# A transformer block on eight cores: softmax inverses through a score bank and DRAM, multiplied in later, and other score groups

## The chip, the cores and the metric

The kernel runs on the 8 cores of one Trainium2 chip. Each core computes 2 of the 16 sequences and exchanges nothing with the others. The metric is the device time in microseconds of the slowest core. The time before is 455.07 us, the median of three runs (453.51 to 456.64).

A core has five engines with queues of their own: PE (TensorE, matmuls), DVE (VectorE), ACT (ScalarE), POOL (GpSimd) and SP (SyncE, which here only issues DMAs). Each works through its instructions strictly in order, and they meet at semaphores.

## What is computed

Sixteen sequences of 512 tokens with 128 features pass a "macaron" block in float32, cut here to what matters:

```python
x = x + 0.5 * ffn(layernorm(x))     # 32 experts, top 8, and a shared expert
x = x + attn(layernorm(x))
x = x + 0.5 * ffn(layernorm(x))

# attn, 16 heads of 64:
q, k, v = split(x @ W_qkv); q, k = rotary(q), rotary(k)
scores  = where(tril, q @ k.T / 8, NEG_INF)
weights = softmax(scores)
out     = (weights @ v).reshape(batch, seq, 1024) @ W_out
```

The change concerns the attention in the middle, and there the division of softmax by its row sum.

## The kernel before

**Stages.** A first feed-forward layer (34 steps of two experts), an attention over 16 head pairs (8 pairs of heads in each of the core's two sequences), and a second feed-forward layer. The attention proper runs from about 136 to 359 us of the span. A head pair is called m, its two heads e = 0, 1. There is no scheduler: each engine's order is written out by hand in a function `head_pair(m)` of its own, one for each of PE, ACT, POOL and DVE.

**What PE does in head_pair(m).** It works on three pairs at once: it projects q and k of pair m+2 (`project`), makes the scores of pair m+1 (`scores`, 128 queries by up to 512 keys a block), transposes the exponentials of pair m (`transposes`, six units; units 0 and 1 are 128 x 512) and multiplies them by v (`attend`, into `misc_ps`). The order before is: project q; transpose unit 0; scores group 0; **inverse_t**; unit 1; `in_attention` (in every fourth pair the output projection of four pairs, `out_burst`; in others a small part of the second layernorm or of the routing); project k; unit 2; scores group 1; unit 3; the values of four pairs ahead while there are any; unit 4; scores group 2; unit 5; attend.

**Score groups.** The blocks of query rows are 3, 2, 1, 0 and reach over 512, 384, 256 and 128 keys (causal). They are made in three groups, (3,), (2,), (1, 0), so of 512, 384 and 256 + 128 columns. Groups alternate between two pairs of PSUM banks, `gate_ps` and `up_ps`, one bank of each for each head; `s_bank` picks them. `maxima` (DVE) takes the row maxima of a group, `exps` (ACT) the exponentials and with them the row sums.

**The inverse.** `inverse(m)` on DVE takes the reciprocal of the row sums: 128 x 8, queries on partitions. But `attend` leaves its result with head dimensions on partitions and queries in columns. So PE transposes the inverses (`inverse_t`, L681) into `qk_ps`, the bank into which the projections also go, DVE copies the 8 x 128 result to SBUF (`take_inverse`, L1381), and SP spreads its 8 rows (2 heads x 4 blocks) over 64 partitions each, with 8 DMAs (`spread_inverse`, L385). When all have landed, DVE multiplies and evicts the attention result (`take_o`, L1386), and PE may write the next pair's result into that bank. k's projection of the next pair waits for `take_inverse`, as both use `qk_ps`.

**What DVE does in head_pair(m).** take_o(m-1); take_projection q (L1356 and L1357, `by_cos` and `swapped`); inverse(m); maxima of group 0 of pair m+1; take_inverse(m); extras; take_projection k; maxima of group 1; unit 4 (L1373); maxima of group 2; unit 5. POOL finishes the rotary embedding (L1083 and L1087) and, late in the attention, issues three DMAs that bring the feed-forward weights back from DRAM (`bring_back`, L1091). ACT copies units 0 to 3, takes the exponentials and copies the values. The routing of the second feed-forward layer's first sequence (`routing(2, a, b)`, L1194 to L1271) is spread over DVE's pairs 11 to 15.

## Time and profile before

| | value |
|---|---|
| median of three runs | 455.07 us (453.51 to 456.64) |
| the profiled execution | 455.55 us |
| its span, slowest core (core 5) | 453.8 us |
| spans of the eight cores | 448.2 to 453.8 us |
| mean granted TensorE clock, by core | 0.958 to 0.969 |
| PE busy | 393.8 us (87%) |
| DVE, ACT, POOL busy | 272.0, 215.5, 197.4 us |
| chain that ended last | PE 33%, SP's queue 13%, DVE 13%, DMA 11% |

The span runs from the first to the last instruction of the slowest core; the profiled execution's own time is 1.8 us longer. "SPq L385" is the time that SP's queue took to issue the spreading DMAs, and "DMA inv_bc<-inv_t" the time until the last of them had landed. Shares of the span hide the stages: in the feed-forward layers PE has next to no idle time, in the attention it has.

### The profile page before, as it was taken

The numbers are of one execution on the slowest core, as the hardware profiler recorded it, in microseconds if no ns is written. First come the engines' busy times: TensorE is split into PE (matmuls) and PEld (weight loads), VectorE is DVE, ScalarE is ACT, GpSimd is POOL, SyncE is SP. The second block draws the span as 40 slices with busy tenths as digits, with TensorE's granted clock in tenths as the row PEclk, the third lists the DMA queues.
The fourth block names the chain that finished last, engine by engine and source line by source line (L and its number), as shares of the span: only waits on it lengthen the run. The fifth ranks groups of instructions, "written<-read, shape, count | busy, mean of one in ns | idle before, by whom it ended". The sixth has DMA issues, their size and how long they took to land.

```text
span 453.8 us, 6130 instructions; the slowest of 8 cores (448.2 to 453.8 us)
## 1 busy us (share of the span) xinstructions
PE 393.8 (87%) x1926; PEld 252.8 (56%) x1926; DVE 272.0 (60%) x643; ACT 215.5 (47%) x512; POOL 197.4 (44%) x166
## 2 busy tenths in 40 slices
PE   6986978999899898889778999869975699979997
PEld 3553656776555564555444565535544356756774
DVE  1582788558766465466555567544882335795555
ACT  3632452546547254645454565534463334435443
POOL 2327683468634354344333364423410035644552
PEclk9997998999989799999999999988998999999999
DMA  7904900000003324442334443344384300000000
GB/s 172 305 18 113 348 4 1 2 0 1 0 1 19 15 16 22 25 23 15 18 21 21 25 22 19 15 86 25 19 204 39 19 0 3 0 0 2 23 2 23
DMA packets 14703, 19.11 MB, mean 42 GB/s; under 512 B 3056, under 2 KB 12016, under 8 KB 14416
## 3 DMA queue, kind: packets, MB, share of 16 engines
q1 hardware_dynamic: 14240, 15.57, 26.2%
q0 software_dynamic: 432, 3.15, 2.4%
q8 instruction: 16, 0.26, 0.2%
q14 instruction: 15, 0.12, 0.1%
HBM read 10.85 MB, written 3.67 MB: 32 GB/s over the span
## 4 chain that ended last, share of the span: by engine, by line
PE 33%; SPq 13%; DVE 13%; DMA 11%; issue 5%; POOL 2%; ACT 0%; DVEq 0%; POOLq 0%; ACTq 0%
SPq L385 13%; DMA inv_bc<-inv_t 11%; PE misc_ps L709 4%; DVE neg_max L1364 3%; PE misc_ps L696 2%; PE gate_or_scores L649 2%; PE out_or_transposed L429 2%; DVE swapped L1357 2%; PE up_or_scores L649 2%; PE out_or_transposed L431 2%; PE out_or_transposed L430 2%; PE up_or_scores L429 2%; PE up_or_scores L431 2%; DVE by_cos L1356 2%; PE up_or_scores L430 1%
## 5 line engine op out<-in xcount | busy, mean ns | idle before, releaser
L1010 POOL TENSOR_TENSOR hidden_lo<-hidden,hidden_hi 128x512 fp32r<-128x512 f32 x56 | 73.2, 1307 | 87.5 <-ACT hidden_hi L874 86.7
L869 ACT ACTIVATE hidden<-gate_or_scores 128x512 f32<-128x512 f32 x63 | 37.6, 599 | 79.3 <-PE gate_or_scores L431 79.0
L1313 DVE TENSOR_TENSOR hidden<-hidden,up_or_scores 128x512 f32<-128x512 f32 x63 | 43.0, 684 | 43.7 <-PE up_or_scores L431 38.7
L1083 POOL TENSOR_TENSOR swapped<-swapped,rot_q 128x512 f32<-128x512 f32 x16 | 20.3, 1268 | 79.7 <-DVE swapped L1357 79.7
L936 ACT COPY e_cols<-out_or_transposed 128x512 f32<-128x512 f32 x32 | 18.8, 589 | 59.2 <-PE out_or_transposed L672 59.2
L874 ACT CAST hidden_hi<-hidden 128x512 fp32r<-128x512 f32 x63 | 38.7, 616 | 15.6 <-PE out_or_transposed L431 9.6
L1293 DVE TENSOR_TENSOR hidden<-hidden,weights_or_transposed 128x512 f32<-128x512 f32 x60 | 40.9, 681 | 6.5 <-PE weights_or_transposed L538 6.5
L696 PE MATMUL misc_ps<-e_cols,v 128*64 128x512 f32 (+3 forms) x256 | 38.4, 440 | 2.7 <-DVE e_cols L1373 2.7
L1386 DVE TENSOR_TENSOR stage<-misc_ps,inv_bc 128x512 f32<-128x512 f32 x16 | 11.1, 692 | 48.1 <-DMA inv_bc<-inv_t 42.7
L1083 POOL TENSOR_TENSOR swapped<-swapped,rot_k 128x512 f32<-128x512 f32 x16 | 20.5, 1282 | 38.5 <-DVE swapped L1357 17.4
L429 PE MATMUL out_or_transposed<-hidden_hi,w 128*128 128x512 f32 x68 | 36.1, 531 | 1.4 <-POOL hidden_lo L1010 1.2
L429 PE MATMUL up_or_scores<-xn_hi,w 128*128 128x512 f32 x68 | 30.2, 445 | 5.5 <-DVE hidden L1313 3.7
L936 ACT COPY e_cols<-weights_or_transposed 128x512 f32<-128x512 f32 x32 | 18.9, 590 | 33.9 <-PE weights_or_transposed L672 33.4
L429 PE MATMUL gate_or_scores<-xn_hi,w 128*128 128x512 f32 x68 | 32.8, 482 | 0.9 <-POOL w L1016 0.5
L1364 DVE TENSOR_REDUCE neg_max<-up_or_scores 128x1 f32<-128x256 f32 (+2 forms) x64 | 27.4, 480 | 7.9 <-PE up_or_scores L649 7.5
L538 PE MATMUL weights_or_transposed<-w_t,sel_expert 96*128 96x512 bf16 x64 | 25.6, 400 | 7.5 <-DVE hidden L1293 6.5
L1364 DVE TENSOR_REDUCE neg_max<-gate_or_scores 128x1 f32<-128x256 f32 (+2 forms) x64 | 27.5, 481 | 7.7 <-PE gate_or_scores L649 7.2
L924 ACT ACTIVATE stage<-gate_or_scores,neg_max 128x512 f32<-128x512 f32 (+2 forms) x48 | 24.0, 511 | 8.2 <-DVE neg_max L1364 8.2
L430 PE MATMUL gate_or_scores<-xn_lo,w 128*128 128x512 f32 x68 | 27.5, 405 | 0.0
L431 PE MATMUL up_or_scores<-xn_hi,w 128*128 128x512 f32 x68 | 27.4, 402 | 0.0
L696 PEld LDWEIGHTS misc_ps<-e_cols,v 128*64 128x64 f32 x256 | 15.8, 136 | 20.7 <-issue 17.6
L431 PE MATMUL gate_or_scores<-xn_hi,w 128*128 128x512 f32 x68 | 27.3, 402 | 0.0
(180 smaller groups left out, 914.6 us busy)
## 6 DMA issues: line engine op xcount, KB each, us to landing
inv_bc<-inv_t SPq DMA_DIRECT2D x128, 32.0 KB, 4.4
stage<-in_w_ffn SPq DMA_DIRECT2D x2, 768.0 KB, 12.0
stage<-in_w_attn SPq DMA_DIRECT2D x3, 512.0 KB, 5.2
w_split_scratch<-w SPq DMA_DIRECT2D x2, 768.0 KB, 11.6
w_split_scratch<-w SPq DMA_DIRECT2D x1, 1536.0 KB, 13.7
w<-w_split_scratch POOLq DMA_DIRECT2D x2, 768.0 KB, 8.4
w<-w_split_scratch POOLq DMA_DIRECT2D x1, 1536.0 KB, 13.4
stage<-in_w_ffn SPq DMA_DIRECT2D x2, 576.0 KB, 8.2
```

Of the source, the lines that this page charges most:

```text
L385: sp.dma_start(inv_bc[m % 2][e * D:(e + 1) * D, j * P:(j + 1) * P], inv_t[m % 2][row:row + 1, :].unsqueeze(1).broadcast_to([1, D, P])).the ...
L429: nc.tensor.matmul(out, w_[0], x_[0], start=start, stop=False, skip_group_check=True)
L430: nc.tensor.matmul(out, w_[0], x_[1], start=False, stop=False, skip_group_check=True)
L431: return nc.tensor.matmul(out, w_[1], x_[0], start=False, stop=stop, skip_group_check=True)
L696: last = nc.tensor.matmul(o_ps[e * D:(e + 1) * D, k * P:T], v[:, k, 2 * hp + e, :], e_cols[e][:, cols], start=(k == 0), stop=(part == 2), ...
L874: copy(hidden_parts[k % PARTS][0][:], hidden_at(k)[:]).then_inc(hi_up, 1)
L936: copy(e_cols[e][:, lo:hi], t_banks[e][:, 0:hi - lo]).then_inc(e_act, 1)
L1010: tt(lo[:], hidden_at(k)[:], hi[:].bitcast(F32), ALU.subtract).then_inc(lo_up, 1)
L1083: tt(swapped[kind][:], swapped[kind][:], rot[kind][:, T:], ALU.mult).then_inc(sin_up, 1)
L1293: nc.vector.tensor_mul(h[:], h[:], wbc_ps[:]).then_inc(hidden_up, 1)
L1313: nc.vector.tensor_mul(h[:], h[:], up_ps[k % 2][:]).then_inc(up_used, 1)
L1364: last = nc.vector.tensor_reduce(neg_max[m % 2][:, at:at + 1], s_bank(m, group, e)[:, S_AT[j]:S_AT[j] + (j + 1) * P], AX.X, ALU.max, negat ...
```

## The change

1. **The spreading.** The 8 x 128 inverses are written to DRAM by one DMA (4 KB), and two DMAs read them back, each a row of 2 KB onto 64 partitions. They replace eight SBUF-to-SBUF DMAs. SP waits in between for the first to land.
2. **The place of the transposed inverses.** They go into columns 384 to 511 of the score bank that group 2 of the next pair is about to use, and no longer into `qk_ps`. The transpose stands directly ahead of those scores, late in the pair; `project` no longer waits for `inv_t_up`.
3. **The order on DVE.** take_o(m-1) comes after the maxima of group 0 rather than first; take_inverse(m) comes after unit 4, ahead of the maxima of group 2, and waits for group 2's scores.
4. **The score groups** are (3,), (2, 0), (1,): 512, 384 + 128 and 256 columns. This frees columns 256 to 511 in group 2's bank.
5. **The extras move.** `in_attention` comes after the values; the layernorm variances go into free columns of a score bank; the routing of turn 2 moves later: steps 2 to 13 all in pair 14, steps 14 to 25 all in pair 15 (before: 3 to 13 in pair 13, 14 to 22 in pair 14, 23 to 25 in pair 15). `scores_of(2)` on POOL goes to pair 14 and `mask_groups(2)` to pair 15. The issues of the weights' return stay where they were.

```diff
-S_GROUPS = [(3,), (2,), (1, 0)]
-S_AT = {3: 0, 2: 0, 1: 0, 0: 2 * P}
+S_GROUPS = [(3,), (2, 0), (1,)]
+S_AT = {3: 0, 2: 0, 0: 3 * P, 1: 0}
+SPARE = 3 * P
...
+        def inv_t_bank(m):
+            return s_bank(m + 1, 2, 0)[0:2 * KB, SPARE:SPARE + P] if m + 1 < HEAD_PAIRS else qk_ps[0:2 * KB, 0:P]
...
+                    rows = inv_dram[m % 2 * 2 * KB:(m % 2 + 1) * 2 * KB, :]
                     sp.wait_ge(inv_t_up, m + 1)
+                    sp.dma_start(rows, inv_t[m % 2][:]).then_inc(inv_out, 16)
+                    sp.wait_ge(inv_out, 16 * (m + 1))
                     for e in range(2):
-                        for j in range(KB):
-                            row = e * KB + j
-                            sp.dma_start(inv_bc[m % 2][e * D:(e + 1) * D, j * P:(j + 1) * P],
-                                         inv_t[m % 2][row:row + 1, :].unsqueeze(1).broadcast_to([1, D, P])).then_inc(inv_in, 16)
+                        line = rows[e * KB:(e + 1) * KB, :].rearrange("(a j) q -> a (j q)", a=1)
+                        sp.dma_start(inv_bc[m % 2][e * D:(e + 1) * D, :], line.broadcast_to([D, T])).then_inc(inv_in, 16)
...
                 def inverse_t(m):
                     pe.wait_ge(inv_up, m + 1)
-                    pe.wait_ge(proj_taken, min(2 * m + 5, 2 * HEAD_PAIRS))
-                    nc.tensor.transpose(qk_ps[0:2 * KB, 0:P], inv_sum[m % 2][:], ident[:]).then_inc(inv_t_ps, 1)
+                    nc.tensor.transpose(inv_t_bank(m), inv_sum[m % 2][:], ident[:]).then_inc(inv_t_ps, 1)
...
@@ head_pair(m) on DVE @@
-                    if m > 0:
-                        take_o(m - 1)
                     if m + 2 < HEAD_PAIRS:
                         take_projection(2 * (m + 2))
                     inverse(m)
-                    if m == HEAD_PAIRS - 1:
-                        routing(2, 23, 25)
                     if more:
                         maxima(m + 1, 0)
-                    take_inverse(m)
...
+                    if m > 0:
+                        take_o(m - 1)
                     if m == 14:
-                        routing(2, 14, 17)
+                        routing(2, 2, 8)
+                    if m == HEAD_PAIRS - 1:
+                        routing(2, 14, 22)
...
                     take_unit(m, 4)
+                    take_inverse(m)
...
                     if more:
                         maxima(m + 1, 2)
                     take_unit(m, 5)
```

How this moves the instructions is seen best on two engines. First PE in a pair of the attention that has neither an output projection nor an extra. L429 to L431 are the projections, L672 the transposes of exponentials, L643 and L649 the mask and the scores, L681 the transpose of the inverses. Before:

```order
L643 MATMUL gate_or_scores<-mask,ident 128x128 [waits exp_up,rotated_up]
L643 MATMUL gate_or_scores<-mask,ident 128x128
L649 MATMUL gate_or_scores<-k,q 128x512 x2
L681 MATMUL qk_ps<-ident,inv_sum 8x128 [waits proj_taken,inv_up]
L672 MATMUL out_or_transposed<-ident,e_rows 128x128 [waits e_dve,exp_up]
L672 MATMUL out_or_transposed<-ident,e_rows 128x128 x3
L429 MATMUL qk_ps<-xn_hi,w 128x512 [waits inv_t_up,proj_taken]
```

In the changed kernel the lines are L679 for the transposes of exponentials, L650 and L656 for mask and scores, and L687 for the inverses:

```order
L679 MATMUL weights_or_transposed<-ident,stage 128x128 [waits e_act,exp_up]
L679 MATMUL weights_or_transposed<-ident,stage 128x128
L687 MATMUL up_or_scores<-ident,inv_sum 8x128 [waits inv_up,exp_up]
L650 MATMUL up_or_scores<-mask,ident 128x128 x2
L656 MATMUL up_or_scores<-k,q 128x256 x2
L679 MATMUL out_or_transposed<-ident,stage 128x128 [waits e_act,exp_up]
```

The inverses' transpose has gone from behind group 0 to a place between unit 4 and group 2, and the projection of k has lost its wait for `inv_t_up`.

Second DVE, one pair. L1386 is take_o, L1356 and L1357 take_projection, L1377 the reciprocal, L1364 the maxima, L1381 take_inverse. Before:

```order
L1386 TENSOR_TENSOR stage<-misc_ps,inv_bc 128x512 [waits inv_in,av_ps]
L1356 TENSOR_TENSOR by_cos<-qk_ps,rot_q 128x512 [waits rotated_up,proj_ps]
L1357 STREAM_SHUFFLE swapped<-qk_ps 128x512
L1377 RECIPROCAL inv_sum<-row_sum 128x8 [waits exp_up]
L1364 TENSOR_REDUCE neg_max<-gate_or_scores 128x1 [waits s_ps] x2
L1381 COPY inv_t<-qk_ps 8x128 [waits inv_t_ps]
L1356 TENSOR_TENSOR by_cos<-qk_ps,rot_k 128x512 [waits rotated_up,proj_ps]
```

In the changed kernel (take_o L1383, take_projection L1350 and L1351, reciprocal L1371, maxima L1358, unit 4 L1367, take_inverse L1378):

```order
L1371 RECIPROCAL inv_sum<-row_sum 128x8 [waits exp_up]
L1358 TENSOR_REDUCE neg_max<-gate_or_scores 128x1 [waits s_ps] x2
L1383 TENSOR_TENSOR stage<-misc_ps,inv_bc 128x512 [waits inv_in,av_ps]
L1350 TENSOR_TENSOR by_cos<-qk_ps,rot_k 128x512 [waits rotated_up,proj_ps]
L1351 STREAM_SHUFFLE swapped<-qk_ps 128x512
L1358 TENSOR_REDUCE neg_max<-up_or_scores 128x1 [waits s_ps]
...
L1367 COPY e_cols<-weights_or_transposed 128x256 [waits t_ps]
L1378 COPY inv_t<-gate_or_scores 8x128 [waits s_ps,inv_t_ps]
L1358 TENSOR_REDUCE neg_max<-gate_or_scores 128x1 [waits s_ps] x2
```

The multiplication has moved behind the maxima of group 0, and the copy of the transposed inverses to near the pair's end.

## Rows read from the trace of the kernel before

**Rows 1.** Waits of one engine for another, 147.5 to 341.1 us: in total, times, longest.

```profile
PE qk_ps L681 <- DVE inv_sum L1377: 18.1, 9, 4.0
PE qk_ps L429 <- DVE inv_t L1381: 4.2, 7, 1.0
...
DVE stage L1386 <- DMA inv_bc<-inv_t: 32.0, 9, 5.5
```

**Rows 2.** Chain that ended last, 228 to 248 us: start us, us, what.

```profile
233.67 0.62 DVE by_cos L1356
234.29 0.70 DVE swapped L1357
...
235.55 0.68 DVE neg_max L1364
236.23 0.20 DVE inv_t L1381
...
236.45 0.46 SPq L385
...
241.86 4.41 DMA inv_bc<-inv_t
```

**Rows 3.** Stretches: us, then busy us of PE, PEld, DVE, ACT, POOL; PEclk, DMA share, GB/s.

```profile
147.50:341.10 193.60, 167.97 (x993) 100.96 (x991) 116.83 (x305) 98.89 (x295) 75.42 (x63) 0.96 0.41 35
230.69:244.09 13.40, 10.84 (x71) 6.60 (x69) 7.63 (x19) 7.04 (x21) 5.11 (x4) 1.00 0.39 20
147.50:164.20 16.70, 14.68 (x80) 9.75 (x76) 7.79 (x20) 7.06 (x23) 7.10 (x6) 0.80 0.39 20
302.80:309.80 7.00, 4.88 (x10) 2.68 (x11) 3.35 (x8) 1.94 (x5) 2.52 (x2) 0.52 0.22 12
...
331.70:341.10 9.40, 8.76 (x61) 4.90 (x59) 7.42 (x31) 6.46 (x21) 0.00 (x0) 1.00 0.93 251
```

**Rows 4.** PE timeline, 236 to 247 us: start us, us, what.

```profile
236.57 0.47 PE L429 MATMUL qk_ps<-xn_hi,w 128*128 128x512 f32 x1 [0.67 <-DVE inv_t L1381]
...
239.25 0.48 PE L429 MATMUL qk_ps<-w,xn_hi 128*128 128x512 f32 x1
...
241.41 0.44 PE L672 MATMUL out_or_transposed<-ident,e_rows 128*128 128x128 f32 x2
...
244.09 0.50 PE L429 MATMUL qk_ps<-xn_hi,w 128*128 128x512 f32 x1
...
245.53 1.13 PE L649 MATMUL up_or_scores<-k,q 64*128 64x512 f32 x4
```

**Rows 5.** DMA issues at the end and in the first 6 us: KB, us to landing.

```profile
out<-x SPq DMA_DIRECT2D x1, 256.0 KB, 2.0
...
x<-in_x SPq DMA_DIRECT2D x1, 256.0 KB, 2.7
```

**Rows 6.** The tile inv_bc, its 128 DMAs.

```profile
DMA to landing us min/median/max: 2.9/4.4/6.7
```

**Rows 7.** DVE timeline, 287 to 372 us.

```profile
312.42 0.95 DVE L1201 RECIPROCAL score<-zero_fix 128x128 f32<-128x128 f32 x1
...
322.14 1.07 DVE L1208 TENSOR_TENSOR hi<-choice 128x64 f32<-128x64 f32 x1
...
324.84 0.69 DVE L1356 TENSOR_TENSOR by_cos<-qk_ps,rot_k 128x512 f32<-128x512 f32 x1
...
327.00 0.62 DVE L1226 TENSOR_TENSOR g_gt<-g_score 128x64 f32<-128x64 f32 x1
...
329.59 0.42 DVE L1373 COPY e_cols<-weights_or_transposed 128x256 f32<-128x256 f32 x1
...
358.89 0.69 DVE L1386 TENSOR_TENSOR stage<-misc_ps,inv_bc 128x512 f32<-128x512 f32 x1 [4.93 <-DMA inv_bc<-inv_t]
```

**Rows 8.** POOL timeline around 329 us: the issue of the weights' return.

```profile
328.82 1.13 POOL L1091 DMA_DIRECT2D w<-w_split_scratch  x2
```

**Rows 9.** Chain, 293 to 304 us, while the first piece of the weights returns.

```profile
296.06 6.69 DMA inv_bc<-inv_t
```

More of the change, by code:

```diff
@@ L466, in rstd_mm @@
                     if n in (3, 4):
-                        pe.wait_ge(o_up, 2 if n == 3 else 10)
+                        pe.wait_ge(o_up, 2 if n == 3 else 11)
                     nc.tensor.matmul(norm_ps[n][:], ones[:], diag[:].rearrange("p j t -> p (j t)"),
@@ L612, in project @@
                     need(pe, proj_taken, r)
-                    if kind == 1 and r // 2 > 1:
-                        pe.wait_ge(inv_t_up, r // 2 - 1)
                     if kind == 0 and r // 2 > 2:
@@ L640, in scores @@
                     diagonal, width = S_AT[js[0]] + js[0] * P, P * len(js)
+                    if group == 2 and m > 0:
+                        inverse_t(m - 1)
+                        if m - 1 in (1, 10):
+                            var_mm(3 if m == 2 else 4)
                     for e in range(2):
@@ L737, in in_attention @@
                         center_mm(4)
-                    if m == 10:
-                        rstd_mm(4)
-                    if m == 11:
+                    if m in (2, 11):
+                        rstd_mm(3 if m == 2 else 4)
+                    if m == 13:
                         logits_mm(2)
@@ L774, in head_pair @@
                         scores(m + 1, 2)
-                    if last:
-                        up_mm(GATES_AHEAD[1])
                     transposes(m, 5)
@@ L951, in head_pair @@
                         exps(m + 1, 0)
+                    take_unit(m, 2)
+                    take_unit(m, 3)
+                    if more:
+                        exps(m + 1, 1)
+                    if V_LEAD + m < V_CHUNKS:
+                        take_values(V_LEAD + m, qk_ps)
                     if m == 0:
@@ L957, in head_pair @@
                         take_w_t(2)
-                    take_unit(m, 2)
-                    take_unit(m, 3)
-                    if more:
-                        exps(m + 1, 1)
-                    if V_LEAD + m < V_CHUNKS:
-                        take_values(V_LEAD + m, qk_ps)
-                    if m == 11:
-                        act_of_logits(2)
                     if more:
                         exps(m + 1, 2)
+                    if m == 13:
+                        act_of_logits(2)
                     if last:
@@ L1424, in head_pair @@
                         maxima(m + 1, 1)
-                    if m == 9:
-                        take_var(4)
+                    if m == HEAD_PAIRS - 1:
+                        routing(2, 23, 25)
+                    if m % BURST == 0 and m > 0:
+                        add_result(m // BURST - 1)
                     if m == 13:
+                        routing(2, 0, 1)
+                    if m == 14:
                         routing(2, 9, 13)
-                    if m == 14:
-                        routing(2, 18, 22)
+                    if m in (2, 11):
+                        scale(3 if m == 2 else 4)
                     take_unit(m, 4)
+                    take_inverse(m)
+                    if m in (1, 10):
+                        take_var(3 if m == 1 else 4)
                     if more:
```

74 lines of the change are left out of this document (26 added, 48 removed).

## Prediction

> **What bounds the kernel now.** I read the waits first. In the stretch that holds the attention from pair 1 to pair 14 (147.5 to 341.1 us), PE waits 18.1 us for the reciprocal of the row sums and 4.2 us for the copy of the transposed inverses, and DVE waits 32.0 us at take_o for the spreading DMAs [rows 1]. The reader is to see one knot: PE's two waits are for instructions that stand behind take_o on DVE. The chain of waits shows it as a loop [rows 2]. DVE projects q, takes maxima and copies the inverses (233.67 to 236.43, 2.76 us), SP issues eight DMAs (236.45 to 241.86, 5.4 us), the last lands 4.41 us later, take_o runs for about 0.6 us, and it begins again. That is 13.3 us, the pair's measured period of 13.40 [rows 3].
>
> Then the stretches: in that pair PE is busy 10.84 us of 13.40, DVE 7.63, ACT 7.04, POOL 5.11 [rows 3]. So with the loop broken PE is next, 2.56 us below. Over the 14 pairs PE is busy 167.97 of 193.60 us: **25.6 us of idle PE is what there is to win**. The four output projections and the layernorm pieces already run in that idle time or fill it, so the gain of a single pair may not be multiplied by 14.
>
> **The inverse's path after the change.** I call C the time from the end of take_inverse's copy to the landing of the last spreading DMA. Now it is 5.4 + 4.41 = 9.8 us. After: a write to DRAM, a wait on SP, two issues, a read. The trace has neither a 4 KB write nor a broadcast from DRAM. The nearest rows are a write of x to DRAM, 2.0 us from issue to landing, and a load of 128 rows of 2 KB from DRAM on an empty queue, 2.7 [rows 5]. With 0.6 for the first of the two issues (0.46 is an issue [rows 2]) and 0.1 between: C = 2.0 + 0.1 + 0.6 + 2.7 = **5.4 us**. I take these because direction and row size are alike. Bounds: 4.6 if the read too takes 2.0; 8.0 if the write takes as long as the quickest spreading DMA, 2.9, and the read as long as the median one, 4.4 [rows 6]. These two come from SBUF sources of one partition with others queued ahead, so I lean to the low end.
>
> The Trainium skill, page "DMA: Bandwidth & Descriptors", section on the anatomy of one DMA, gives a fixed cost of about 2.0 us plus the bytes at 436 GB/s; the bounce pays the fixed cost twice in series, which speaks against it. By that, 4.0 + 0.6 for 4 + 256 KB + 0.7 for the issues is an estimate of 5.3 us, and the sum would be the same.
>
> **Does C bind?** take_inverse now comes right after group 2's scores. From there PE does unit 5 and attend (241.41 to 244.09, 2.68 us) and in the next pair reaches the end of group 0's scores 2.57 us after its start (244.09 to 245.53 + 1.13) [rows 4]; DVE's two maxima of 512 take some 1.2 us more (0.68 each with overlap [rows 2]). So DVE comes to take_o 6.5 us after the scores, 6.1 us after the copy's end. C = 5.4 fits. If C is longer, DVE stands, and behind take_o stand its projection of k (0.62 + 0.70 [rows 2]), then PE's values, which need `qk_ps`. DVE would have k taken at 3.8 + 0.6 + 1.3 = 5.7 us of the pair. PE reaches the values at about 6.1: 2.6 for group 0, 0.4 for unit 1, then k's projection to the values, 236.57 to 239.25 [rows 4], 2.7, and 0.4 for the 128 columns that group 1 gained. So 0.4 us more is free, and C binds from 6.5 us on. Then the period is C + 4.3: copy 0.3, take_o 0.6, projection 1.3, values to group 2's end 2.1 (239.25 to 241.41 [rows 4], less the 128 columns).
>
> **The parts, in us against the profiled execution (455.55; its span is 453.8).**
>
> - PE's idle time in pairs 1 to 14: **-25.6**. The group sizes move work between groups 1 and 2 but add none on PE, ACT or DVE. Group 2's maxima and exponentials get shorter, and they stand ahead of the next pair's first transpose; this covers the later take_inverse. The eight DMA issues become three, on a queue that nobody else uses.
> - Clock: the granted clock is 0.80 in 147.5 to 164.2 and 0.52 in 302.8 to 309.8; the latter follows PE's longest wait, 4.0 us, and both levels are 1.2 and 2.4 GHz mixed. At 1.00 these would be 3.3 and 3.4 us shorter. The waits ahead of them go, but nothing here proves that the dips go with them, so I take half: **-3.4** (0 to -6.7).
> - Pair 14 becomes DVE's. Before, it took 9.40 with PE busy 8.76 [rows 3]. Now DVE holds: group 0's scores at 1.8 (no q to project), maxima 1.2, take_o 0.6, routing 2 to 8 with 0.95 for the reciprocal and 322.14 to 324.84, 2.7, for steps 3 to 8 [rows 7] and 0.7 (estimate) for POOL's share in between, maxima 1.3, steps 9 to 13 with 327.00 to 329.59, 2.6 [rows 7], unit 4, take_inverse, maxima, unit 5 with 1.8, the end of attend 0.6: 14.3. Against 8.76, whose idle time is already counted: +5.5.
> - The weights' return is issued at 328.82, a moment after pair 15's k is rotated [rows 8]. In the new order that is where take_inverse(13) is. A spreading DMA in the first return took 6.69 instead of 4.4 [rows 9], 2.3 more. The write goes just ahead of it, the read runs in it: C(13) = 7.7, while pair 14 without a projection allows 5.3. DVE stands 2.4 us, all of it in pair 14: **+2.4** (0 to 4.7). With the item above, **+7.9**. The first return meets pair 12 with an output projection, where PE has work; nothing.
> - layernorm pieces: `center_mm` now stands behind the values, and ACT's two passes behind the values' copy. By my count of that pair ACT ends them 1.1 us after attend could start, in pairs 0 and 9: +2.2. The first pair starts 0.8 sooner, since group 2 has 128 columns less ahead of the first transpose. **+1.4**.
> - Semaphore hops at PE's joints, 0.1 a pair: **+1.4**.
> - The last pair: before, take_o(15) starts at 358.89 [rows 7], 17.8 after attend(14). Now take_inverse(14) is 2.0 before attend(14)'s end, so take_o(14) is at -2.0 + 0.3 + 5.4 = 3.7; it takes 0.6, then 19 routing instructions at 0.25 (11 took 2.70 [rows 7]), 4.6, the weights' transpose, unit 4: 1.2, copy 0.3, C again 5.4: 15.8. **-2.0**. This is where C counts twice in full.
>
> Sum: -25.6 - 3.4 + 7.9 + 1.4 + 1.4 - 2.0 = -20.3, so 435.2 against the profiled execution; the median of the runs stood 0.5 below that: **434.7 us**.
>
> **Rivals.**
>
> 1. *The bounce is middling, C of 6.5 to 8.* For: the spreading DMAs landed in 2.9 to 6.7 us [rows 6], and 64 rows read one DRAM address. Against: both nearest rows are short. At C = 8 an ordinary pair takes 12.3 and not 10.9; ten pairs have no output projection, +14, and pair 14 and the last +5: 454. At 7.3, about 444. The same price, 0.5 to 1.5 a pair, would come from another link that I hold covered: group 1's exponentials (now four a pair) on ACT, group 2's maxima, or DVE's k.
> 2. *No gain.* Rival 1 at its upper end, or the routing tail dearer by 10 us than counted: 451 to 459.
> 3. *Slower: the bounce replaces the eight DMAs as the loop.* If both legs are of the slow kind, write 4.4 and read 6.69, as under other traffic [rows 6, 9], C = 11.8 and the period C + 4.3 = 16.1 against 13.4: ten pairs, +27, and with +8 and two slow C's at the end 490. It decides from C = 9.1. For it: all eight cores do it at once, and a long write would show nowhere in this trace. Against: the DMA engines are busy 0.39 in a pair [rows 3] and the change takes away most of that load. The Trainium skill's same section says the fixed cost is mostly the write's receipt and can be surprisingly long with HBM as target; no row here shows a long one.
> 4. *The clock comes wholly back and the return does not collide:* -3.3 - 2.4 - 1.4: 427.6, or a little below.
>
> **Chances.** Forecast, PE bound in the ordinary pairs, 427 to 441: 0.70. Rival 1: 0.15 (441 to 450.5). Below 427: 0.03. Rival 2: 0.06. Rival 3: 0.06. Range: 427 to 447, which leaves out the top third of rival 1, 2, 3 and the tail below, near 0.2. About 1% is what a measurement can tell from no change: faster 0.88, same 0.06, slower 0.06.
>
> **What would show it.** In the new profile an ordinary pair should take 10.9 us, PE's waits for inv_sum and inv_t be gone, take_o wait for nothing in pairs 1 to 12, C be near 5.4 (landings near 2.0 and 2.7). Pair 14 should take some 16.7 us with DVE nearly full, the last attend be followed by a wait of about 3 us for the DMA. A take_o that idles behind the DMA in ordinary pairs means rival 1 or 3; PE waiting for ACT or maxima means a link I took as covered. The forecast is wrong if the period is above 11.5, or if the two last pairs give back more than 12 us.

## The result and the profile after

The changed kernel takes **432.59 us** (median of 4 runs, 432.28 to 433.13) against 455.81 for the kernel before in the same comparison: ratio 0.950, 95% interval 0.946 to 0.954, which is 5% faster. The forecast was 434.7, its range 427 to 447. Now and then an execution of any of these kernels has the cores of one die at a lower granted clock and is some per cent longer; the ratios here and below leave such executions out, while the medians 450.92, 460.52 and 424.09 below include one each. The total hides two larger moves that go against each other, and the smaller one is worth more to a reader than the sum.

The profiled execution took 432.54 us, with a span of 430.8 on its slowest core (424.3 to 430.8). From the page of the changed kernel: the busy time of the engines, the hardware queue (packets, MB, share of the 16 DMA engines), and the chain by engine.

```profile
PE 386.5 (90%) x1926; PEld 249.9 (58%) x1926; DVE 268.5 (62%) x643; ACT 212.9 (49%) x512; POOL 197.5 (46%) x166
...
q1 hardware_dynamic: 6816, 15.63, 11.5%
...
PE 56%; DVE 7%; DMA 5%; ACT 3%; issue 3%; POOL 2%; SPq 0%; DVEq 0%; POOLq 0%; ACTq 0%
```

Before, the chain was 33% PE and 13% SP's queue; SP's queue is gone from it and the share of the DMAs has halved. Stretches of the changed kernel, core 5, with the columns of [rows 3]: pairs 1 to 13, pair 14, the second half of pair 14 alone, and one ordinary pair.

```profile
149.50:301.60 152.10, 151.15 (x934) 92.63 (x932) 101.72 (x256) 90.70 (x276) 74.75 (x61) 1.00 0.09 29
301.60:321.20 19.60, 10.82 (x61) 5.50 (x59) 8.83 (x32) 6.44 (x20) 0.85 (x2) 0.75 0.47 134
311.30:321.20 9.90, 4.14 (x14) 1.53 (x16) 7.54 (x30) 2.96 (x12) 0.85 (x2) 0.50 0.01 2
217.89:228.45 10.56, 10.56 (x72) 6.58 (x68) 7.55 (x19) 6.82 (x21) 5.11 (x4) 1.00 0.07 25
```

An ordinary pair is 10.56 us with PE busy in all of it; it was 13.40 with 10.84 busy [rows 3]. Over pairs 1 to 13 PE has 0.95 us of idle time left of 152.10. But pair 14, which was 9.40, is 19.60, with PE busy in 10.82 of it. The waits that PE has left, pairs 1 to 13 first (us in total, times, longest), then pair 14, say why:

```profile
PE misc_ps L702 <- ACT cen L823: 1.0, 1, 1.0
...
PE misc_ps L702 <- DVE stage L1383: 4.5, 1, 4.5
PE misc_ps L702 <- DVE e_cols L1367: 4.0, 1, 4.0
```

The two waits of [rows 1], 18.1 and 4.2 us, are gone. In pair 14 PE stands for take_o (L1383) and for the copy of unit 4 (L1367), both on DVE. DVE's own waits for the spread inverses from pair 1 on, and the copy and take_o in the timeline of DVE (start us, us, instruction, in brackets the idle time before it and its releaser):

```profile
DVE stage L1383 <- DMA inv_bc<-inv_scratch: 15.3, 3, 7.2
```

```profile
215.74 0.28 DVE L1378 COPY inv_t<-up_or_scores 8x128 f32<-8x128 f32 x1 [0.53 <-PE up_or_scores L656]
...
222.05 0.68 DVE L1383 TENSOR_TENSOR stage<-misc_ps,inv_bc 128x512 f32<-128x512 f32 x1
...
312.28 0.69 DVE L1383 TENSOR_TENSOR stage<-misc_ps,inv_bc 128x512 f32<-128x512 f32 x1 [7.17 <-DMA inv_bc<-inv_scratch]
...
324.57 0.69 DVE L1383 TENSOR_TENSOR stage<-misc_ps,inv_bc 128x512 f32<-128x512 f32 x1 [3.25 <-DMA inv_bc<-inv_scratch]
...
335.93 0.69 DVE L1383 TENSOR_TENSOR stage<-misc_ps,inv_bc 128x512 f32<-128x512 f32 x1 [4.86 <-DMA inv_bc<-inv_scratch]
```

Where 32.0 us in nine waits stood [rows 1], three waits stand, and all are in the last three multiplications. In the ordinary pairs take_o, like the row at 222.05, waits for nothing. The chain of waits shows the three, start us, us, what:

```profile
299.46 0.29 DVE inv_t L1378
299.77 1.30 DMA inv_scratch<-inv_t
301.09 0.44 SPq L393
...
301.57 10.61 DMA inv_bc<-inv_scratch
...
312.28 0.69 DVE stage L1383
...
319.72 1.29 DMA inv_scratch<-inv_t
...
321.51 2.96 DMA inv_bc<-inv_scratch
...
332.94 2.90 DMA inv_bc<-inv_scratch
```

The write takes 1.30 us and an undisturbed read 2.90 to 2.96. The read that starts at 301.57 takes 10.61. What it met is seen in the timeline of POOL and in the DMA issues between 299 and 313 us (KB, median us to landing):

```profile
299.67 1.13 POOL L1088 DMA_DIRECT2D w<-w_split_scratch  x2
```

```profile
w<-w_split_scratch POOLq DMA_DIRECT2D x1, 1536.0 KB, 11.8
w<-w_split_scratch POOLq DMA_DIRECT2D x1, 768.0 KB, 7.3
inv_bc<-inv_scratch SPq DMA_DIRECT2D x2, 128.0 KB, 10.3
```

The return of the weights, 2.3 MB in two DMAs, is issued 0.2 us after the inverses' copy begins. The larger one is issued last, at 300.25, and lands 11.8 us later, at 312.0; the inverses land at 312.19. The small read ends when the large one does. It is so on all eight cores: C(13), the C of pair 13, is 10.5 to 12.5 us on them, and the read lands 0.1 to 0.4 us behind the return.

**Where the 23 us are.** By the two profiled executions:

| stretch | before | changed | difference | predicted |
|---|---|---|---|---|
| start to the end of attend(0) | 147.5 | 149.5 | +2.0 | +0.3 |
| pairs 1 to 13 | 184.2 | 152.1 | -32.1 | -26.0 |
| pair 14 | 9.4 | 19.6 | +10.2 | +7.4 |
| to take_o(15) | 17.8 | 14.7 | -3.1 | -2.0 |
| from there to the end | 94.9 | 94.9 | 0.0 | 0 |
| whole | | | -23.0 | -20.3 |

The predicted column is the prediction's terms put to their stretches: pairs 1 to 13 hold 25.0 of the 25.6 us of idle time, 3.4 of clock, less 1.3 for joints and 1.1 for pair 9; pair 14 holds 7.9 and 0.1 for joints less its own 0.6 of idle time. The +2.0 in the first row is within the spread of the cores: in the one profiled execution of the kernel before, the end of attend(0) lies between 147 and 151 us.

### The profile page after: what moved, and what is told of

It reads as the page before. It is cut to its first block, busy times and chain, and to the rows that moved or that the text cites. A ratio compares the mean times of both kernels' runs of the same rounds, so it can differ in the third digit from the quotient of the medians.

```text
span 430.8 us, 6048 instructions; the slowest of 8 cores (424.3 to 430.8 us)
## 1 busy us (share of the span) xinstructions
PE 386.5 (90%) x1926; PEld 249.9 (58%) x1926; DVE 268.5 (62%) x643; ACT 212.9 (49%) x512; POOL 197.5 (46%) x166
## 3 DMA queue, kind: packets, MB, share of 16 engines
q1 hardware_dynamic: 6816, 15.63, 11.5%
## 4 chain that ended last, share of the span: by engine, by line
PE 56%; DVE 7%; DMA 5%; ACT 3%; issue 3%; POOL 2%; SPq 0%; DVEq 0%; POOLq 0%; ACTq 0%
PE misc_ps L702 7%; PE out_or_transposed L679 5%; PE gate_or_scores L656 5%; PE up_or_scores L656 5%; DMA inv_bc<-inv_scratch 4%; PE misc_ps L715 4%; PE weights_or_transposed L679 4%; PE qk_ps L436 3%; PE qk_ps L438 2%; PE qk_ps L437 2%; PE out_or_transposed L436 2%; PE out_or_transposed L437 2%; PE out_or_transposed L438 2%; PE up_or_scores L436 2%; PE up_or_scores L438 2%
## 5 line engine op out<-in xcount | busy, mean ns | idle before, releaser
L702 PE MATMUL misc_ps<-e_cols,v 128*64 128x512 f32 (+3 forms) x256 | 40.4, 458 | 10.6 <-DVE stage L1383 4.5
L543 PE MATMUL weights_or_transposed<-w_t,sel_expert 96*128 96x512 bf16 x64 | 25.6, 399 | 7.5 <-DVE hidden L1287 6.7
L1358 DVE TENSOR_REDUCE neg_max<-up_or_scores 128x1 f32<-128x384 f32 (+2 forms) x64 | 27.4, 478 | 4.8 <-PE up_or_scores L656 4.8
L1350 DVE TENSOR_TENSOR by_cos<-qk_ps,rot_q 128x512 f32<-128x512 f32 x16 | 11.0, 690 | 30.5 <-PE qk_ps L438 30.4
L1358 DVE TENSOR_REDUCE neg_max<-gate_or_scores 128x1 f32<-128x384 f32 (+2 forms) x64 | 27.4, 479 | 4.1 <-PE gate_or_scores L656 3.9
L437 PE MATMUL up_or_scores<-xn_lo,w 128*128 128x512 f32 x68 | 27.5, 405 | 0.0
## 6 DMA issues: line engine op xcount, KB each, us to landing
stage<-in_w_ffn SPq DMA_DIRECT2D x2, 768.0 KB, 10.6
w<-w_split_scratch POOLq DMA_DIRECT2D x1, 1536.0 KB, 11.8
```

What stands on the lines that cost most here:

```text
L437: nc.tensor.matmul(out, w_[0], x_[1], start=False, stop=False, skip_group_check=True)
L702: last = nc.tensor.matmul(o_ps[e * D:(e + 1) * D, k * P:T], v[:, k, 2 * hp + e, :], e_cols[e][:, cols], start=(k == 0), stop=(part == 2), ...
L1358: last = nc.vector.tensor_reduce(neg_max[m % 2][:, at:at + 1], s_bank(m, group, e)[:, S_AT[j]:S_AT[j] + (j + 1) * P], AX.X, ALU.max, negat ...
```

## The experiments

**The theory after the result:** the bounce through DRAM breaks the loop and brings all of the gain, and more; the late order adds about 1 us in an ordinary pair and gives back more than that at the end, where the return collides with the inverses' read and DVE has the routing to itself. **Rivals:** the order brings the gain and the bounce is only a quicker way to do it; the new groups bring it; or pair 14's loss is the routing's alone and not the return's.

### One part at a time

**The late order with the eight old DMAs** (the changed kernel otherwise):

```diff
-                    sp.dma_start(rows, inv_t[m % 2][:]).then_inc(inv_out, 16)
-                    sp.wait_ge(inv_out, 16 * (m + 1))
                     for e in range(2):
-                        line = rows[...]
-                        sp.dma_start(inv_bc[m % 2][e * D:(e + 1) * D, :], line.broadcast_to([D, T])).then_inc(inv_in, 16)
+                        for j in range(KB):
+                            row = e * KB + j
+                            sp.dma_start(inv_bc[m % 2][e * D:(e + 1) * D, j * P:(j + 1) * P], inv_t[m % 2][row:row + 1, :]...)
```

> The changed kernel with the old spreading (eight SBUF-to-SBUF DMAs) in the new order. Theory A (the new order only works because the bounce made C, the time from the copy of the inverses to the last landing, 4.8 us; above 6.5 us the period is C + 4.3): C is again near 9.8, an ordinary pair takes 14.1 us (13.4 before, 10.6 in the changed kernel), a pair with an output projection 17 to 17.5, and the whole 470 to 490 us, slower than the kernel before. Rival theory B (the later multiplication alone gives the inverse a whole pair of time, and the bounce matters little): pairs stay below 11.5 and the whole below 445 us.

Measured: 512.63 us, ratio 1.120 (1.116 to 1.123), above what was expected. Of this kernel: the chain's first and last issues and the last landing, one ordinary pair and the long stretch, and PE's wait in it.

```profile
246.54 0.46 SPq L391
...
250.79 0.85 SPq L391
251.68 4.92 DMA inv_bc<-inv_t
```

```profile
233.00:249.60 16.60, 13.65 (x70) 7.86 (x68) 7.64 (x19) 7.01 (x21) 5.09 (x4) 0.79 0.36 19
165.00:372.00 207.00, 167.86 (x870) 96.82 (x866) 95.01 (x236) 85.31 (x255) 67.75 (x56) 0.87 0.33 21
```

```profile
PE qk_ps L435 <- DVE swapped L1350: 33.1, 10, 5.1
```

From the first issue to the landing it is 10.1 us. The loop through the late order (copy, DMAs, take_o, k, values, group 2's scores, copy) should close in C + 4.3 = 14.4. It took 16.1 in pair 6, from copy to copy. The mechanism is the expected one, PE waits 3.3 us a pair for DVE's k. What was missed is that these waits cost more than themselves: the granted clock is 0.87 over 207 us and 0.79 in this pair, so the same 70 matmuls take 13.65 us in place of 10.8, and some of them stand in the loop. Not every such wait brings the clock down: the kernel before kept 1.00 in a pair with 2.56 us of them [rows 3]. Which do is not shown. The change without its bounce is worse than doing nothing, by 55 us (512.63 against 457.27).

**The bounce alone**, in the kernel before with its order and groups:

```diff
+                    sp.dma_start(rows, inv_t[m % 2][:]).then_inc(inv_out, 16)
+                    sp.wait_ge(inv_out, 16 * (m + 1))
                     for e in range(2):
-                        for j in range(KB):
-                            sp.dma_start(...)
+                        sp.dma_start(inv_bc[m % 2][e * D:(e + 1) * D, :], line.broadcast_to([D, T])).then_inc(inv_in, 16)
```

> The kernel before with the bounce through DRAM alone: old order, old groups, inverses still transposed into qk_ps. Theory A: C falls from 9.8 to about 4.8 us and take_o no longer waits for a DMA in ordinary pairs. What is left is PE's wait at k's projection for the copy of the transposed inverses, some 1.0 us, so an ordinary pair takes 11.6 us; the routing stays spread out, so pair 14 keeps its 9 to 10 us. The whole 426 to 436 us, no slower than the changed kernel. Theory B (the later multiplication is what gains): the bounce alone leaves take_o in front of DVE's queue, pairs stay above 12.5 us, and the whole is above 443 us.

Measured: 427.19 us, ratio 0.934 (0.932 to 0.937), inside what was expected, and **faster than the changed kernel**. One ordinary pair, the waits of PE over three pairs, and that wait in the timeline:

```profile
210.91:222.69 11.78, 10.76 (x72) 6.59 (x68) 7.86 (x19) 7.02 (x23) 5.09 (x4) 1.00 0.10 25
```

```profile
PE qk_ps L431 <- DVE inv_t L1383: 3.1, 3, 1.0
```

```profile
227.26 0.47 PE L431 MATMUL qk_ps<-xn_hi,w 128*128 128x512 f32 x1 [1.02 <-DVE inv_t L1383]
```

C is 4.6 to 4.8 and the loop is broken; the pair falls from 13.40 to 11.78. The 1.02 us that are left are PE waiting for the copy of the inverses, which in this order shares `qk_ps` with the projection of k; it is the second row of [rows 1]. The late order removes exactly this: 11.78 becomes 10.56, and of the 1.22 us, 1.02 are this wait. Against this kernel, the changed one gains 10.2 us in pairs 1 to 13 (152.1 in place of 162.35). But from attend(13) to take_o(15) it takes 34.3 in place of 20.2, +14.1. With -0.3 at the start and +1.7 at the end that is +5.3, and the profiled executions differ by 432.54 - 427.22 = 5.3. Which part of the 14.1 is the late multiplication's and which the later routing's, this comparison does not separate. In this kernel C(13) is long too, 8.02, but not by the return: the write alone takes 3.0 us, and the return is issued at 309.04, when the copy had ended 6.6 us before and both reads were under way. What made the write long is not known. It costs nothing here, as take_inverse stands near the start of a pair.

**The groups alone**, in the kernel before:

```diff
-S_GROUPS = [(3,), (2,), (1, 0)]
-S_AT = {3: 0, 2: 0, 1: 0, 0: 2 * P}
+S_GROUPS = [(3,), (2, 0), (1,)]
+S_AT = {3: 0, 2: 0, 0: 3 * P, 1: 0}
```

> The kernel before with the score groups of the change alone (512, 384 + 128, 256). Theory A (the groups only make room for the transposed inverses, and their own effect is 128 columns less ahead of the first pair's first transpose): 0 to 1 us less than the kernel before, ordinary pairs still 13.4 us. Rival (the shorter group 2 shortens every pair): pairs of 13.0 us or less and 6 us or more in all.

Measured: 455.49 us, ratio 0.997 (0.993 to 1.000). An ordinary pair:

```profile
220.47:233.92 13.45, 10.85 (x72) 6.60 (x68) 7.63 (x19) 6.92 (x21) 5.10 (x4) 1.00 0.39 21
```

It is the pair of before in every column to within about 0.1 us. By the ratio the groups give 1.6 us, between 0 and 3; they make the room in group 2's bank that the late order needs.

### The size of C, and the place of the multiplication

**One hop more**, a copy from DRAM to DRAM, to lengthen C in the changed kernel:

```diff
+                    sp.dma_start(hop, rows).then_inc(hop_in, 16)
+                    sp.wait_ge(hop_in, 16 * (m + 1))
                     for e in range(2):
-                        line = rows[e * KB:(e + 1) * KB, :]...
+                        line = hop[e * KB:(e + 1) * KB, :]...
```

> The changed kernel with one more DMA in the inverses' path: DRAM to DRAM, 4 KB, waited for before the two spreading reads. The output is unchanged. C was 4.75 us; the trace of the changed kernel leaves 6.0 us between the copy and take_o. Theory A (the bound formula of the prediction: free up to 6.1, PE held from 6.5, then period C + 4.3): C becomes 6.5 to 7, DVE idles 0.5 to 1 us ahead of take_o, an ordinary pair takes 10.8 to 11.3 us in place of 10.6, and with two full C's at the end the whole is 438 to 446 us. Rival (DVE's slack swallows it, and only the last pairs pay): ordinary pairs stay at 10.6 and the whole at 435 to 438 us.

Measured: 450.92 us, ratio 0.987 (0.982 to 0.993), above what was expected. An ordinary pair, and take_o in the timeline of DVE:

```profile
212.90:224.09 11.19, 10.82 (x71) 6.61 (x68) 7.62 (x19) 6.92 (x21) 5.10 (x4) 1.00 0.10 27
```

```profile
228.98 0.69 DVE L1387 TENSOR_TENSOR stage<-misc_ps,inv_bc 128x512 f32<-128x512 f32 x1 [0.65 <-DMA inv_bc<-hop_scratch]
```

With C at 6.6 to 6.7, take_o waits 0.65 and the pair takes 11.19, which is C + 4.5. The prediction had C bind from 6.5 with a period of C + 4.3, and this is the one run that has C at that point. The hop was not evenly long, though: in pairs 2, 11, 12 and 13 C was 8.7 to 10.7, with dips of the clock (0.88 from 290 to 330 us). The pairs behind the first three of these took 12 us more than in the changed kernel, which is more than the whole missed by. In pairs 11 and 13 the weights' returns were under way (issued at 287.5 and 316.4); for pairs 2 and 12 no cause is known.

**The multiplication first**, as before, in the changed kernel; the copy stays late:

```diff
@@ head_pair(m) on DVE @@
+                    if m > 0:
+                        take_o(m - 1)
                     if m + 2 < HEAD_PAIRS:
                         take_projection(2 * (m + 2))
                     inverse(m)
                     if more:
                         maxima(m + 1, 0)
-                    if m > 0:
-                        take_o(m - 1)
```

> The changed kernel with take_o(m-1) first on DVE again, as before; take_inverse stays late, the bounce stays. Theory A (the two moves belong together: a late copy needs a late multiplication): the copy ends 1.9 us ahead of attend's last matmul, C = 4.75 ends 2.4 us after DVE could multiply, and q's projection, the maxima of group 0 and k's projection now stand behind it: ordinary pairs 11.8 to 12.6 us in place of 10.6, the whole 446 to 460 us. Rival (DVE has 3 us of slack in a pair and swallows it): pairs below 11.0 us and the whole below 438 us.

Measured: 460.52 us, ratio 1.008 (1.004 to 1.012), at the upper edge of what was expected. An ordinary pair, and take_o:

```profile
214.01:226.40 12.39, 10.81 (x71) 6.60 (x68) 7.55 (x19) 6.93 (x21) 5.07 (x4) 1.00 0.07 23
```

```profile
229.32 0.69 DVE L1383 TENSOR_TENSOR stage<-misc_ps,inv_bc 128x512 f32<-128x512 f32 x1 [3.80 <-DMA inv_bc<-inv_scratch]
```

DVE stands 3.80 us at the head of this pair, and 51.1 us in 13 such waits from 150 to 330 us, with q's projection behind it. So the two moves on DVE belong together: with the copy alone moved the kernel is 28 us slower than the changed one, nearly the 30 us that the bounce gave.

### What pair 14 lost

**The return held back** until C(13) has landed:

```diff
                         pool.wait_ge(proj_ps, 2 * HEAD_PAIRS)
+                        pool.wait_ge(inv_in, 32 * 14)
                         bring_back(0)
```

> The changed kernel; POOL issues the last two DMAs of the weights' return only when the inverses of pair 13 have landed. Theory A (the 7.2 us that DVE stands in pair 14 are the two returns of weights in the DMA engines ahead of the 256 KB read): C(13) falls from 12.5 to about 4.8 us and the low clock in pair 14 goes; the return now runs from about 305 to 317 us and meets C(14), which becomes 6 to 10 us, so part is given back: 425 to 431 us. Rival (the long C(13) comes from something else in that pair, as the write into DRAM or SP's queue): C(13) stays above 9 us and the time stays within 1 us of the changed kernel's 432.6.

Measured: 427.36 us, ratio 0.935 (0.932 to 0.937), inside what was expected. The tile of the spread inverses, its DMAs to landing, and DVE's wait for them:

```profile
DMA to landing us min/median/max: 2.7/2.9/4.1
```

```profile
DVE stage L1384 <- DMA inv_bc<-inv_scratch: 9.7, 3, 4.9
```

The longest landing falls from 10.6 to 4.1, C(13) from 12.45 to 5.90 (4.5 to 4.8 on the seven other cores), pair 14 from 19.60 to 13.07. C(14), which now meets the return, is 5.71, a little under the 6 to 10 expected. The return itself is issued at 305.0 and is down at 314.0; from 330 us on no engine waits for it. One wait on an idle queue gives 5.2 us (6.9 by the ratios).

**No return at all**, in the changed kernel (left out: the last two parts of the weights' return and the waits on them, so the first six steps of the feed-forward compute with the weights that lie there):

```diff
-                        bring_back(0)
-                        bring_back(1)
```

> The changed kernel without the last two DMAs of the weights' return and without the waits for them: the second layer's first 6 steps multiply by what lies there, so the output is not the reference's; the work on every engine is the same. It measures the collision by itself. Theory A: C(13) is 4.8 us, pair 14 takes 12.5 to 13.5 us, held by DVE, and the whole is 422 to 427 us, so the collision costs 6 to 10 us of which the run with the later return got 5 back. Rival (C(13) was long because of the pair's own order): pair 14 above 17 us, the whole above 430.

Measured: 427.50 us, ratio 0.935 (0.932 to 0.937). Pair 14 in it:

```profile
303.30:315.40 12.10, 8.73 (x61) 4.94 (x59) 8.64 (x31) 6.33 (x20) 0.86 (x2) 1.00 0.08 22
```

Without the return C(13) is 4.69 and pair 14 takes 12.1 to 12.2. The collision's whole price is 432.6 - 427.5 = 5.1 us (by the ratios, 0.0155 of 457, 7.1), under the 6 to 10 expected in microseconds and inside it by the ratios. It is as much as holding the return back gives, so that move leaves nothing of it. It also gives pair 14's own size: 12.2 and not the predicted 14.3, as DVE's chain, which holds it, is shorter than I had it. PE is busy in 8.73 of it at a granted clock of 1.00, where the changed kernel had 10.82 at 0.75.

**The tail reordered.** On top of the held return: PE transposes the routing weights after attend(15), into `qk_ps`, rather than inside pair 15, and DVE does take_inverse(15) and routing 9 to 22 ahead of take_o(14), and routing 23 to 25 behind unit 5; `inv_in` becomes two semaphores by parity, so that two transfers may be under way.

```diff
                     if more:
                         maxima(m + 1, 0)
+                    if last:
+                        take_inverse(m)
+                        routing(2, 9, 13)
+                        routing(2, 14, 22)
                     if m > 0:
                         take_o(m - 1)
```

> The kernel of the run with the return after pair 13 (427.4 us) with DVE's end of the attention reordered: routing 9 to 13 go from pair 14 to pair 15, take_inverse(15) stands ahead of the routing and of take_o(14), routing 23 to 25 behind unit 5, and the weights' transpose goes after attend(15) into qk_ps. The spreading uses a semaphore for each of its two buffers, since two may now be in flight. Theory A (the end is a serial chain on DVE: C(14), routing 14 to 25, unit 4, copy, C(15)): C(15) now runs beside C(14) and the routing, the way from attend(14) to take_o(15) falls from 15.7 to 10 to 11 us, pair 14 from 13.1 to 12: 420 to 424 us. Rival (the routing's result is needed as early by the second layer, so the time only moves): 426 us or more.

Measured: 424.09 us, ratio 0.928 (0.922 to 0.934), at the edge of what was expected. Pair 14 takes 10.89 in place of 13.07, and attend(14) to take_o(15) 12.3 in place of the held return's 15.7. C(14) now runs under the return and is 7.66. C(15) is 6.94, but its copy ends at 316.22, when the return is down (315.93): its write is issued behind C(14)'s two reads and its own reads 3.2 us after the copy, in place of 1.3. DVE waits 2.2 us for C(15) and not at all for C(14). Against the held return alone (0.932 to 0.937) the intervals overlap a little, so the 3 us of the whole are not shown by the times; the two stretches are.

**The routing spread** further, over pairs 12 to 15, with the logits in pair 12:

```diff
+                    if m == 12:
+                        routing(2, 0, 1)
...
+                    if m == 13:
+                        routing(2, 3, 8)
+                    if m == 14:
+                        routing(2, 9, 13)
+                        routing(2, 14, 17)
```

> The previous kernel with the routing spread as in the kernel before or earlier: the logits' matmuls in pair 12 ahead of the output projection, steps 0 to 2 in pair 12, 3 to 8 in pair 13, 9 to 17 in pair 14, 18 to 25 in pair 15. Theory A (pair 14 takes 13.1 us because DVE holds 11 us of its own and routing work, against some 9 us on PE): pair 14 falls to 9 to 10 us, pair 12 grows by at most 1 us, the whole 415 to 420 us, below both kernels. Rival (pair 14 is then held by something else, as the return of the weights or ACT): pair 14 stays above 11.5 us and the whole within 2 us of the previous kernel.

Measured: 422.28 us, ratio 0.927 (0.922 to 0.932). This cannot be told from the run before it, and it is the outcome that the rival expected. Pair 14 is 11.69, but pair 12 now takes 14.73 and pair 13 12.04, where they had been 13.3 and 10.7: the routing steps 3 to 8 ahead of units 4 and 5 in pair 13 hold up its `e_cols`, and PE waits 2.0 for them. Work moved into a pair that PE already fills is only moved.

**The return in two**, with the routing placed anew, on top of the run before. The return's first part is issued in pair 13, ahead of that pair's inverses, and the second after C(13); routing 3 to 8 goes before group 0's maxima in pair 14, and 9 to 22 before take_o(14).

```diff
+                    if m == 13:
+                        pool.wait_ge(proj_ps, 2 * HEAD_PAIRS - 1)
+                        bring_back(0)
                     if m == 14:
                         pool.wait_ge(proj_ps, 2 * HEAD_PAIRS)
-                        bring_back(0)
+                        pool.wait_ge(inv_in[1], 32 * 7)
                         bring_back(1)
```

> From the kernel with the spread routing: the first piece of the return (768 KB) is issued at the start of pair 13, as soon as q's last projection is done; the second (1536 KB) when the inverses of pair 13 have landed. Routing 3 to 8 stand in pair 14 ahead of the maxima of group 0, where DVE waits for scores anyhow; steps 9 to 22 in pair 15 ahead of take_o(14). Theory A (what is left in the last three pairs is the return over C(14) and C(15), 7.8 and 7.4 us in place of 4.7, and routing 3 to 8 ahead of unit 5 in pair 13, 2.0 us of PE): pair 13 takes 10 us, the two C's fall to 5 to 6.5, the whole 416 to 420 us. Rival (DVE's total work in the last three pairs is the bound, wherever it stands): 421 to 425 us.

Measured: **418.27 us**, ratio 0.915 (0.912 to 0.918), inside what was expected, and the fastest of all. Pairs 14 and 15, and what PE still waits for from 303 to 335 us:

```profile
303.15:312.02 8.87, 8.59 (x62) 4.96 (x59) 6.81 (x25) 6.24 (x21) 0.59 (x1) 1.00 0.56 187
312.02:322.26 10.24, 7.64 (x53) 5.37 (x49) 6.44 (x33) 4.62 (x7) 0.40 (x1) 1.00 0.21 71
```

```profile
PE misc_ps L702 <- DVE stage L1380: 2.6, 1, 2.6
```

Its return, in the DMA issues from 294 to 314 us:

```profile
w<-w_split_scratch POOLq DMA_DIRECT2D x1, 1536.0 KB, 6.8
w<-w_split_scratch POOLq DMA_DIRECT2D x1, 768.0 KB, 5.1
```

Pair 14 is PE's again, 8.87 us with 8.59 busy. The two pieces land in 5.1 and 6.8 us in place of 7.3 and 11.8, now that they run one after the other. C(14) and C(15) are 7.4 and 6.5, C(14) longer than the 5 to 6.5 I had expected. SP's queue shows what holds it, the write of pair 14's inverses and then its two reads, which SP issues when the write has landed:

```profile
310.17 0.27 SPq L389 DMA_DIRECT2D inv_scratch<-inv_t  x1
313.56 1.07 SPq L393 DMA_DIRECT2D inv_bc<-inv_scratch  x2
```

The write of 4 KB takes 3.4 us in place of 1.3. The second piece, issued at 306.56, lands at 313.36, and the write lands with it. On the other cores the two landings are less than 1 us apart. So it is the write that the return holds here, where in the changed kernel it was the read.

From attend(13) to take_o(15) this version takes 19.6 us, where the changed kernel took 34.3 and the bounce alone 20.2: the late order need not lose at the end, once the routing and the return make room for it. How much of the 4 us against the run before is the return's and how much the routing's was not separated. This version beats both kernels, by 8.5% and, going by the ratios, by 3.7%.

## Why the prediction was near, and where its steps were off

- **What bounds the kernel: borne out.** PE's two waits and DVE's nine at take_o were one knot, and with the DMAs' leg shortened PE is busy in 151.15 of 152.10 us. Of the 25.0 us of idle time in pairs 1 to 13, 24.0 came. But the cut that does it is the bounce. The prediction costed the change as one thing and never asked what each part is worth. The loop of [rows 2] would have told: with C = 5.4 in the old order it is 2.76 + 5.4 + 0.6 = 8.8 us, far under PE's 10.8, so the bounce by itself had to free PE up to the wait of [rows 1] that the order removes.
- **C = 5.4: measured 4.6 to 4.8 in most pairs.** (4.9 to 5.5 in pairs 0, 7, 11 and 12.) The write takes 1.30 in place of the 2.0 read off the x that goes out, and the read 2.9 in place of 2.7, behind an issue of 0.44 in place of 0.6. The measured C is at the lower bound given, which by its own terms is 2.0 + 0.1 + 0.6 + 2.0 = 4.7 and not 4.6. The Trainium skill, page "DMA: Bandwidth & Descriptors", section "Anatomy of one DMA", gives a fixed cost of about 2.0 us for DMAs that GpSimd issues, heaviest where HBM is written; its rule made nearly the same sum, 5.3. Here SP issues the write, on the hardware queue, and it is the shorter of the two legs, 1.30 us: for a 4 KB write on this queue the page's figure is too high.
- **The ordinary pair, 10.9: measured 10.56.** The +1.4 for the joints did not appear. C had 6.04 us of room (the copy ends at 216.01, take_o starts at 222.05) where I had counted 6.1, and the point from which it binds, with the period behind it, held within 0.2 us in the run with the third hop.
- **Clock, -3.4, half of 6.7: it came back wholly in these pairs,** 1.00 in place of 0.96, and was then lost again in a place that I had not looked at: 19.60 us of pair 14 at 0.75. Its lower half is the stretch from 311.3 to 321.2 us, at 0.50 (1.2 GHz), which sets in while PE stands in the wait of 4.5 us. PE is busy in only 4.14 us of it, so it cost at most 2.1 us. The term of 3.4 us for the stretch at 0.52 has the same flaw: PE was busy in 4.88 us of it [rows 3], worth 2.4. The third hop and the eight DMAs show the same, a waiting PE and a lower clock.
- **Pair 14, 16.7: measured 19.6, the step with the largest miss, from two terms that partly cancel.** The collision was there, at the DMA and in the pair that I had named. But C(13) was 12.45 and not 7.7, and DVE stood 7.17 us, not 2.4. I took the 2.3 us from a read that had met the first return [rows 9]. That return is one DMA of 768 KB; this one is two, of 2.3 MB together, and the read lands only when they have. I had carried the delay over without its size. The bound I gave, 0 to 4.7 for this term, was too low as well. DVE's own work was 12.2, not 14.3, as the run without the return shows. Routing 3 to 8 takes 1.8 us and 9 to 13 takes 1.3, where I had taken 2.7 and 2.6 from [rows 7]. Those stretches hold single steps that last until POOL's rotation of the moment ends; the timelines of DVE and POOL before show one:

```profile
327.79 1.17 DVE L1229 TENSOR_TENSOR g_tie<-g_eq,before 128x64 f32<-128x64 f32 x1
```

```profile
327.62 1.26 POOL L1087 TENSOR_TENSOR k<-by_cos,swapped 128x512 f32<-128x512 f32 x1
```

In the changed kernel's pair 14 POOL has nothing to rotate, and the same step takes 0.23 us.
- **Layernorm pieces: the stall is as sized.** 0.95 us for ACT's `cen` in pair 0 and in pair 9, where I had 1.1. The 0.8 that the start should give is lost in the spread of the cores.
- **The last pair, -2.0: measured -3.1.** It counts C twice, and C(14) and C(15), 4.78 and 5.10, are together 0.9 shorter than taken; that is most of the 1.1.
- **The rivals.** Rivals 1 to 3 needed a C of 6.5 or more and fell with 4.75. What lies beyond 9.1, from where the path is a loss, was tried with the eight DMAs, whose C of 10.1 gave 16.1 a pair and 512 us: rival 3 would have been dearer than its 490, since it left the clock out. Of rival 4 the half with the clock came, the half without a collision did not, and that the run with the return held back, 427.36, is at its 427.6 is chance, as its pair 14 and its C's are other than counted.

The forecast had the mechanism, but that it came within 2.1 us is partly luck. A shorter C, a better clock and joints that cost nothing gave 7 us more than counted, and pair 14 took 3 of them back; the core-to-core spread at the start took 2. Of the 8.1 us by which 934 matmuls are less busy (159.21 to 151.15), the two pairs with the low clock give 5.9. The rest is spread thinly over the others, at a clock of 1.00: in every run shown whose PE waits within an ordinary pair, its 71 or 72 matmuls are recorded as busy 10.8 us, and in the changed kernel, where it does not wait, 10.56. Read so, idle time alone undercounts what the waits cost by 0.2 to 0.3 us a pair. What stays open is what made single writes long with no return near, and whether transfers of other queues would be held as long by a return of this size.

## What to carry to other kernels

When a change has several parts, put each part alone against the loop that binds; here the transfer's route carried the whole gain and the reordering, though it did what it was meant to, cost more at the end of the stage than it gave in the middle, until the end was arranged for it. Count the pairs at a stage's end as their own case: here nothing covered a late multiplication there, and the bulk transfers started there. Before a bulk return is issued, look which small transfer somebody waits for: a wait on an idle queue gave 5 us, and with the return cut in two and the work of the tail set anew it was 14.

## What the runs showed of the hardware that I had not expected

- **The route and layout of a broadcast decide what it costs the DMA engines.** The same 256 KB, spread to 128 partitions, keep the 16 engines busy in 0.39 of a pair as pieces of 512 bytes out of one SBUF partition [rows 3], and in 0.07 as rows of 2 KB out of DRAM (the row of the ordinary pair above). The hardware queue's share fell from 26.2% to 11.5% with as many MB and half the packets (14240 and 6816). By bytes I would have expected no difference. Length of row and source changed together, and no run separates them.
- **A write of 4 KB to DRAM lands in 1.30 us,** so a detour of write, wait, issue and read takes 4.65 us where the direct route took 9.8.
- **A small transfer issued behind a bulk return on another queue ended with the return:** a read of 128 KB took 10.61 us in place of 2.9, landing 0.2 us after 2.3 MB had (0.1 to 0.4 on the eight cores), and in the fastest version a write of 4 KB took 3.4 us in place of 1.3. In the first return, of 768 KB, a piece took 6.69 [rows 9]; with the return held back the longest of all reads was 4.1 on the profiled core.
- **PE's waits are dearer than their length.** Waits of 3.3 us a pair came with a granted clock of 0.87 over 207 us, which made 70 matmuls 13.65 us long in place of 10.8. But 2.56 us in a pair of the kernel before [rows 3] and 1.58 in one of the run with the multiplication first came with 1.00.
- **A DVE step can last until POOL's step ends.** 1.17 us in place of 0.23 for 128 x 64 elements beside POOL's rotation, ending 0.1 us behind it; the steps of 1.07 and 0.62 us in [rows 7] end behind one in the same way.
